# Graph convolutions one and three: the bias term moves from a TensorE matmul to VectorE's eviction of the product

## The diff under test

In passes n = 0 and n = 2 the bias matmul goes, and the product closes after the weight matmul. VectorE evicts it in place of ScalarE, as bias (one number per partition) times root degree plus the product; for that the root degree is loaded broadcast to all 128 partitions. The relu comes at the later evictions: on ScalarE after the transposes in pass 0, in VectorE's row scaling in pass 2. Passes 1 and 3 stay as they were.

```diff
-        degree = sb("degree", [1, GROUP])
+        degree = sb("degree", [P if lane else 1, GROUP])
...
-                        wait_alone(sp, S["passed"], S["product"], g - 3)
-                        sp.dma_start(degree[s][:, :], root_degree[bass.ds(at(g) * GROUP, GROUP)].rearrange("(o n) -> o n", o=1))\
+                        wait_alone(sp, S["passed"], S["y"] if lane else S["product"], g - 3)
+                        sp.dma_start(degree[s][:, :], root_degree[bass.ds(at(g) * GROUP, GROUP)].rearrange("(o n) -> o n", o=1)
+                                     .to_broadcast([P if lane else 1, GROUP]))\
                           .then_inc(S["degree_in"][s], 16)
...
                         wait_alone(pe, S["passed"], S["agg"], g + 1)
-                        wait_alone(pe, S["passed"], S["degree_in"][m], landed(g, m, 4, 16))
+                        if final:
+                            wait_alone(pe, S["passed"], S["degree_in"][m], landed(g, m, 4, 16))
                         wait_alone(pe, S["passed"], S["y"], g)
-                        pe.matmul(b_product[0:out_wide, :], c.gcn_w[n][:, :], agg[s][0:wide, :], start=True, stop=False)
-                        pe.matmul(b_product[0:out_wide, :], bias_row, degree[m][0:1, :], start=False, stop=True)\
-                          .then_inc(S["product"], 1)
+                        last = pe.matmul(b_product[0:out_wide, :], c.gcn_w[n][:, :], agg[s][0:wide, :], start=True, stop=lane)
+                        if final:
+                            last = pe.matmul(b_product[0:out_wide, :], bias_row, degree[m][0:1, :], start=False, stop=True)
+                        last.then_inc(S["product"], 1)
...
-                            act.copy(plain[s4][:, :], b_rows[:, 0:TILES * HID2]).then_inc(S["plain_rows"], 1)
+                            act.activation(plain[s4][:, :], b_rows[:, 0:TILES * HID2], ACT.Relu).then_inc(S["plain_rows"], 1)
...
                     g = live(i, 1)
-                    if g is not None:
+                    if g is not None and final:
                         s = (u - 1) % 2
                         act.wait_ge(S["product"], g + 1)
...
                     g = live(i, 1)
                     if g is not None and lane:
-                        s = (u - 1) % 2
+                        s, m = (u - 1) % 2, (u - 1) % 4
+                        wait_alone(dve, S["passed"], S["degree_in"][m], landed(g, m, 4, 16))
+                        wait_from(dve, S["y_turned"], g - 1)
+                        dve.wait_ge(S["product"], g + 1)
+                        dve.scalar_tensor_tensor(y[s][0:out_wide, :], degree[m][0:out_wide, :], c.gcn_b[n][0:out_wide, :],
+                                                 b_product[0:out_wide, :], ALU.mult, ALU.add).then_inc(S["y"], 1)
                         dve.wait_ge(S["n_y2"], g + 1)
...
-                            dve.tensor_tensor(tiles(rows[s][:, :]), tiles(b_rows[:, :]),
-                                              over_features(columns(e.z_scale, g), D), ALU.mult).then_inc(S["rows"], 1)
+                            dve.scalar_tensor_tensor(tiles(rows[s][:, :]), tiles(b_rows[:, :]), 0.0,
+                                                     over_features(columns(e.z_scale, g), D), ALU.max, ALU.mult)\
+                               .then_inc(S["rows"], 1)
```

## The computation

```python
def _gcn_conv(h, W, b, src, dst, norm, n_nodes):
    h = h @ W
    msg = h[src] * norm[:, None]
    out = jax.ops.segment_sum(msg, dst, num_segments=n_nodes)
    return out + b
x1 = jax.nn.relu(_gcn_conv(x, W1, b1, src, dst, norm, n))       # 128 -> 64 features
x2 = jax.nn.relu(_gcn_conv(x1, W2, b2, src, dst, norm, n))      # 64 -> 64
return jnp.concatenate([x1, x2], axis=1)
...                                                             # the last network: 128 -> 128 -> 128
x = _layernorm(x + network(x), axis=-1)
```

## Baseline

| | before |
|---|---|
| median of 3 runs | 8731.94 us (8731.45 to 8732.07) |
| the profiled execution's own time | 8722.15 us |
| its span in the profile | 8720.4 us |
| TensorE busy | 7470.5 us, 86% |
| VectorE busy | 6325.8 us, 73% |
| ScalarE busy | 4185.7 us, 48% |
| GpSimd busy | 5601.6 us, 64% |
| bias and product matmuls, all four passes | 595.6 and 580.9 us, 784 each |
| ScalarE's evictions of the product, all four passes | 232.9 us, 392 |

### Its profile

One profiled execution on the slowest core, in us unless ns is written; L12 is line 12 of the kernel. 1 busy time (PEld: TensorE's weight loads), 2 busy tenths in 40 slices (PEclk: granted clock), 3 DMA queues, 4 the chain that ended last, 5 costly groups with the idle time before them and its releaser, 6 DMA issues. The chain is left out here.

```text
span 8720.4 us, 140613 instructions
## 1 busy us (share of the span) xinstructions
PE 7470.5 (86%) x25143; PEld 3850.5 (44%) x25143; DVE 6325.8 (73%) x19140; ACT 4185.7 (48%) x8728; POOL 5601.6 (64%) x6217
## 2 busy tenths in 40 slices
PE   4899997999997999979999999799977789965554
PEld 1455554444443444446666566444422245532222
DVE  7444443567666888879888889788878878865555
ACT  0466665566665777744444444455523345510000
POOL 0677775877766777655444454477665556667777
PEclk8999998999998999976666666699955589965555
DMA  1588886555554555522222222277767778853332
GB/s 28 171 252 250 252 250 207 148 167 167 163 150 143 169 169 171 162 75 73 68 72 71 69 72 71 72 225 230 224 177 183 182 223 270 269 152 105 104 105 82
DMA packets 1347019, 1350.40 MB, mean 155 GB/s; under 512 B 310215, under 2 KB 958020, under 8 KB 1346764
## 3 DMA queue, kind: packets, MB, share of 16 engines
q1 hardware_dynamic: 1203420, 1110.74, 41.8%
q0 software_dynamic: 137984, 235.27, 11.4%
q10 hardware_dynamic: 5360, 1.99, 0.1%
HBM read 828.51 MB, written 528.35 MB: 156 GB/s over the span
## 5 line engine op out<-in xcount | busy, mean ns | idle before, releaser
L990 POOL DMA_INDIRECT conv_src_rows<-t_h,conv_at_src x784 | 823.2, 1050 | 261.6 <-issue 188.4
L1745 ACT ACTIVATE gcn_y<-bank 64x512 f32<-64x512 f32 (+1 forms) x392 | 232.9, 594 | 1375.2 <-PE bank L1682 1375.2
L1228 ACT ACTIVATE conv_phi<-bank,phi_b 128x512 f32<-128x512 f32 x588 | 402.7, 686 | 523.0 <-PE bank L1107 521.8
L1667 PE MATMUL bank<-ident,gcn_summed 128*128 128x128 f32 (+1 forms) x1568 | 339.6, 357 | 358.7 <-DVE gcn_summed L1787 348.8
L1106 PE MATMUL bank<-conv_srcT,w_src 128*128 128x512 f32 x1176 | 606.9, 598 | 5.2 <-ACT conv_srcT L1196 3.9
L1107 PE MATMUL bank<-conv_ownT,w_own 128*128 128x512 f32 x1176 | 603.9, 595 | 0.0
L1682 PE MATMUL bank<-gcn_degree,l_row 1*64 1x512 f32 (+1 forms) x784 | 595.6, 849 | 0.0
L1681 PE MATMUL bank<-gcn_agg,gcn_w 128*128 128x512 f32 (+2 forms) x784 | 580.9, 833 | 0.0
L1091 PE MATMUL bank<-conv_mean,psi_w 128*128 128x512 f32 x1176 | 554.9, 594 | 2.6 <-ACT conv_convT L1274 2.6
L1145 PE MATMUL bank<-conv_psi,psi_w 128*128 128x512 f32 x1176 | 553.4, 593 | 0.3 <-ACT conv_psi L1206 0.3
L1156 PE MATMUL bank<-conv_phi,phi_w 128*128 128x512 f32 x1176 | 553.5, 593 | 0.0
(11 more groups left out here) (346 smaller groups left out, 20038.6 us busy)
## 6 DMA issues: line engine op xcount, KB each, us to landing
conv_inv<-inv_count SPq DMA_DIRECT2D x294, 256.0 KB, 5.1
t_h<-conv_rows SPq DMA_DIRECT2D x196, 256.0 KB, 3.6
t_h<-conv_n_h SPq DMA_DIRECT2D x196, 256.0 KB, 3.4
gcn_mask<-same_next SPq DMA_DIRECT2D x392, 128.0 KB, 3.6
gcn_res_rows<-t_x SPq DMA_DIRECT2D x196, 256.0 KB, 2.9
conv_mask<-same_prev SPq DMA_DIRECT2D x196, 128.0 KB
conv_n_columns<-x_columns SPq DMA_DIRECT2D x98, 256.0 KB, 5.8
conv_n_rows<-x SPq DMA_DIRECT2D x98, 256.0 KB, 5.9
```

What stands on the lines that cost most here:

```text
L990: pool.indirect_dma_start(rows_[:, j * D:(j + 1) * D], None, table[:, :], bass.IndirectOffsetOnAxis(ap=index[:, j:j + 1], axis=0))\
```

## A guess before measuring

The prediction took TensorE to set the pace before, and a loop between TensorE and VectorE after the change: 8732 + 310 (loop at full clock) + 125 (lower clock), about 9165 us, range 8980 to 9460.

## Timing with the edit

New time over old: 1.0537, so slower.

The changed kernel takes 9199.18 us, median of four runs (9195.4 to 9207.52), against 8731.69 us: ratio 1.0537, 95% interval 1.0519 to 1.0555. It is slower by 467 us. The forecast was 9165 us in a range of 8980 to 9460.

The account below looks back on a forecast made before the run.

Parts of the forecast that it names:

- this loop: Passes 0 and 2: VectorE's eviction waits for TensorE's product before scan and next sum; expected to cost more than the eviction itself.
- The loop's length at full clock: Passes 0 and 2: a round of some 8.2 us and 8.1 us, adding 310 us at full clock.
- The 0.2 us allowed for semaphores and a longer row scaling: Part of VectorE's round in pass 2: about 0.2 us, added to the 0.75 us eviction, 2.64 us and 4.51 us.
- The clock's share: Sum-to-product delay, passes 0 and 2: at average clock 0.8, 2.64 us become 3.3; 0.65 us on 196 groups, about 125 us.
- VectorE's added work: Passes 0 and 2: a 0.75 us eviction, pass 2's relu adding little; alone brings VectorE to the old period.
- the strongest contrary case: Passes 0 and 2: product ready when VectorE arrives, eviction fills idle time, near 8735 us; within 0.2% had chance 0.04.
- The load: Broadcast root degree in passes 0 and 2: adds 256 KB a group, which the longer period absorbs.

## Review

### Why the prediction was right, and which term was too small

The change took one of TensorE's matmuls of about a microsecond out of each group of 512 edges in the first and the third graph convolution, 98 groups in each. It gave VectorE the eviction of the product instead, at a place in its fixed order where the product wasn't ready. The kernel went from 8732 to 9199 us; 9165 was forecast.

**The main cause is a wait of VectorE for TensorE, closed into a loop.** In one step TensorE first turns the rows that VectorE has just summed, then multiplies for the other stream of nodes, and only then makes the product. With the eviction placed early in VectorE's step, VectorE can't reach its scan and its next sum before that product is there, and TensorE can't go on before that sum. The forecast named this loop, and two runs show it. With TensorE's product put ahead of turning the sum, and nothing else changed, the kernel took 8782 us. With the eviction put behind the scan on VectorE, it took 8818 us. Moving one instruction on either engine gives back 417 or 381 of the 467 us.

**The loop's length at full clock was sized nearly right.** The forecast summed 8.1 us a group for the third convolution and 8.2 for the first, from the delay between sum and product, the eviction and the rest of VectorE's step; before the change a group took 6.31 and 6.84 us. With TensorE's idle time filled by two spare matmuls a group, the granted clock was 1.00 in the stretches read, and a group took 7.94 and 8.26 us. The cost at full clock was put at 310 us; this kernel took 9014.5 us, 281 above the kernel before. The 0.2 us allowed for semaphores and a longer row scaling was too much in the third convolution: with the relu in it the scaling takes 685 ns, against 682 before, and the eviction, 0.75 us long, puts off VectorE's next instruction by 0.67 us.

**The clock's share was the term that was mis-sized.** The forecast took a mean clock of 0.8, stretched the 2.64 us between sum and product by it to 3.3, and got 125 us from 0.65 us on each of 196 groups. The runs show 185 us, 9199 less 9014.5. The mean was well guessed for the first convolution (0.81; 0.89 in the third), but the step that failed is to spread that mean evenly over the 2.64 us. The clock has two levels, 2.4 GHz (a granted clock of 1.00) and 1.2 GHz (0.50), and the low one comes right behind TensorE's wait for the sum, where the matmuls stand that VectorE waits for. In one round of the third convolution the granted clock was 1.00 over TensorE's wait of 2.37 us and 0.63 on average over the 3.50 us behind it: the product came 3.96 us after the sum. In the next round it stayed at 1.00, and the product came after 2.64 us, just what the forecast had read. So a slow round costs 1.32 us and not 0.65. The product's matmul, 1.02 us at full clock, took 1.5 us or more in 34 of 42 rounds read in the first convolution and in 25 of 46 in the third. As an estimate from these, 1.32 us in that share of 98 groups each is 175 us, near the 185.

These are mean durations in the first convolution, from the view of groups by form, in the changed kernel and then in the kernel with the idle time filled (busy us, mean ns, idle):

```profile
L1683 PE MATMUL bank<-gcn_agg,gcn_w 128*64 128x512 f32 x83 | 70.8, 951 | 0.0
L1674 PE MATMUL bank<-gcn_n_xT,gcn_w 128*64 128x512 f32 x84 | 68.6, 912 | 0.0
...
L584 PE MATMUL bank<-ident,gcn_n_sum 128*128 128x128 f32 x168 | 28.0, 290 | 0.0
```

```profile
L1676 PE MATMUL bank<-gcn_n_xT,gcn_w 128*64 128x512 f32 x98 | 52.5, 618 | 0.0
L1685 PE MATMUL bank<-gcn_agg,gcn_w 128*64 128x512 f32 x98 | 50.0, 592 | 0.0
L584 PE MATMUL bank<-ident,gcn_n_sum 128*128 128x128 f32 x196 | 32.2, 287 | 0.0
```

The product's matmul is 1.6 times as long (951 against 592 ns), the other stream's 1.5 times, and the transposes at the end of TensorE's step take the same (290 and 287 ns); in a round read there the clock was back at 1.00 by then. A stretch by 1/0.81 would be 1.23. By the groups' times the first convolution lost 1.27 us a group to the clock (9.53 less 8.26 us) and the third 0.73 (8.67 less 7.94), together 98 x 2.00 = 196 us, also near the 185 measured; the forecast had 0.65 for both.

The two misses have opposite signs, 29 us too much for the loop and 60 too little for the clock. That 9165 came within 34 us of 9199 is in part their cancelling.

The Trainium skill, "TensorE: Matmul & The Clock Gate", section "HAM oscillation — how this bites in real kernels", tells of a kernel whose every tile starts throttled because TensorE has just waited for data. This trace agrees in part: behind a wait of 2.37 us the product's matmul took 1.91 us, against 1.02 at full clock, but in 21 of 46 rounds of the third convolution it took 1.02 us behind a wait of about the same length. There the wait was for a DMA, here for VectorE.

**VectorE's added work is a small part.** The forecast had the 0.75 us eviction fit into VectorE's idle time, at about the old period. With the wait removed by making the product earlier on TensorE, 49 us of loss stay (8782 against 8733 us), with VectorE busy 93% of the time. So the strongest contrary case that the forecast named, the product ready in time and the kernel near 8735 us, was tried, and it is still slower by 0.6%: VectorE has less room than that case assumed.

**The load was rightly set aside.** It adds 256 KB a group, and without it for all but eight of the 196 groups the kernel took 9212 us, no less than the 9199 with it.

The 467 us can thus be laid out as about 185 for the clock, 233 for the loop at full clock and 49 for VectorE's work (the steps from 9199 to 9014.5, 8782 and 8733). The split follows this order of undoing; the parts aren't independent, since the low clock costs this much only where VectorE waits for the product.

### What to carry to other kernels

Before an eviction moves to another engine, look in both engines' timelines at when the product is ready and where the new owner then stands in its fixed order: a busy share with room in it says nothing about a wait that closes a loop. Here, taking a microsecond off the busiest engine cost 2.4 to 2.7 us a group, and making the product one place earlier on TensorE gave nine tenths of it back. Where such a wait leaves TensorE idle, price the matmuls right behind the wait at the low clock, not at the stretch's mean; that is an upper bound, since here not every round had it.

### What the runs showed of the hardware

More work on TensorE made the kernel faster: two matmuls a group that nothing reads, 1.9 us of a wait of about 2.4, raised the granted clock from 0.81 and 0.89 to 1.00 and took 185 us off. The length of TensorE's wait alone did not decide whether the clock fell behind it: in the third convolution, behind waits of 2.31 us, the product's matmul took 1.02 us in some rounds and 1.91 us in others. The mean clock says little of the cost: at 0.81, the product's matmul was 1.6 times as long and the transposes later in the same step not longer at all. A low clock also costs less where VectorE doesn't wait for the product: with the eviction behind the scan, the granted clock in the first convolution was still 0.83 and the product's matmul still 745 ns on average, but VectorE waited 4.5 us in 400 for it, and a group took 7.50 us and not 9.53. How much of the 7.50 us is the clock's was not isolated.
